# A vision tower on one core: a new order of steps for the score passes, and tokens 4p+t at partition p

## Chip, cores and metric

The kernel runs on one core of a Trainium2 chip. The metric is the device time of the one launch in microseconds (us), the median of several runs.

## What is computed

Eight images (batches) of 512 tokens with 64 channels of two kinds (`ecg`, `pcg`). Three blocks follow one another:

```python
# block 1: four small attentions (query and key of 8 numbers, value of 64), two used per half
def _attn(q, k, v, scale):
    scores = jnp.einsum('bld,bmd->blm', q, k) / scale
    w = jax.nn.softmax(scores, axis=-1)
    return jnp.einsum('blm,bmd->bld', w, v)
ecg_out = qkv_ecg_inter + alpha * qkv_ecg_intra
pcg_out = qkv_pcg_inter + gamma * qkv_pcg_intra
h = jnp.concatenate([ecg_out, pcg_out], axis=-1)              # 8 x 512 x 128
h = jnp.concatenate([broadcast(cls_tok), h], axis=1)           # one class token ahead of each image
# block 2: eight heads with sigmoid in place of softmax, on the normalised h
logits = jnp.einsum('bhid,bhjd->bhij', q + rel_content_bias, k)
h = h + jnp.einsum('bhij,bhjd->bhid', jax.nn.sigmoid(logits), v)
# block 3: each token to the 2 best of 8 experts (128 -> 512 -> 128, relu), weighted by softmax shares
h = h + _moe_forward(_layernorm(h), Wr, br, W1, b1, W2, b2)
```

The order of the tokens within an image matters for none of the sums. It matters only where they are read in (the input lies as 128 channels x 512 tokens per image) and where they are written out.

## The kernel before

**Steps and the plan.** The work is cut into named steps, each of which has instructions on several engines: `max` (a pair of score rows), `exp`, `tanh`, `fu` and so on. The function `plan` makes one list of all 1,089 steps, `PLAN`, and every engine walks this same list and issues its part of each step. So the list sets the order on every engine's queue at once, and an engine that has to wait in one step keeps all its later steps waiting. `plan` builds streams (the token steps of an image, its head steps, its routing steps, the expert tiles), spreads each stream over a span of rounds (`SPANS`) in proportion to the lengths in `LENGTH` and `LONG`, and `weave` merges them by due time. The numbers of these tables are not used for anything but the order.

**A round.** In round b the PE works on three things at once: the token steps of image b+1 (block 1), the head steps of image b (block 2), the routing of image b-1. From round 3 on the expert tiles (block 3) come in between; `SHARE` says how many up to the end of which round. In this text a round begins with step `tk`, whose three matmuls stand at L1121 to L1123.

**Token steps** (image b+1): `k`, `q` (L1139, L1143) project the tokens to keys and queries, `v` (L1146) to values. Then come eight `max` steps, the score passes: two score matmuls (L1155) into two banks of W, the row maximum on DVE (L924), and exp on ACT with the sum taken along (L627, twice, in place). `neg`, `shift` and `rcp` turn these into shifts of the queries and reciprocals of the sums. Eight `exp` steps compute the scores the other way round (L1169, exp on ACT L621), `av` multiplies them by the values (L1220), `ot`, `norm`, `ln1`, `xT`, `xp` bring the result, normalised, to the heads.

**Head steps** (image b): sixteen `tanh` steps (six matmuls L1198 into two banks of W, one tanh of 128x1024 on ACT, L635) and eight `use` steps (L1210), which read the result of two `tanh` each; `qp` and `kp` project queries and keys; `mix` (L1227 to L1229) adds the heads' result to the stream.

**Routing** (`mid`, `lnb`, `yT`, `logits`, `topa` to `topd`, `rank`, `pos`): small DVE work between a few matmuls; `pos` makes GpSimd scatter the rows to the experts' lists in DRAM (Xs). `scha` to `schd` compute which expert the next tiles of 128 rows belong to.

**Expert tiles:** `ft` transposes a tile (L1250), `fu` and `fy` are eight matmuls each (L1258, L1263) with relu on ACT (L690) between and a scatter of the result to Z by GpSimd behind (L598). Step `ldw` loads a tile's weights (578 KB, L467), `ldr` its rows, both on SP. `kept` loads seven experts' weights for the end (L480). 72 tiles are needed; tile 49 and those after it can begin only when the last image is routed, its rows are scattered, and `blanks` has filled the lists' ends (L474).

**Banks.** W has six PSUM banks, given out in the order of the list, one or two to a step (`W_SLOTS`). A step may write its banks when the steps that had them before have been read. So the list also says which earlier step each matmul waits for.

**The end.** When all rows are in Z, SP loads 512 KB per image (L510), DVE adds twice (L1062, L1063), ACT stores 256 KB per image (L697). Before, partition p holds the tokens 128t+p, so that one partition's part of an image is four pieces of 1 KB in Z and four of 512 B in the output.

## Time and profile before

| | us |
|---|---|
| median of 3 runs | 796.84 (796.75 to 800.13) |
| the profiled execution | 796.51 |
| its span | 794.6 |
| PE busy | 667.7 |
| ACT busy | 448.5 |
| DVE busy | 386.6 |
| granted TensorE clock, mean | 0.881 of full speed |

The profile is one execution. Its pages give times in us from the start of the span. PE is the TensorE, PEld its weight load, ACT the ScalarE, DVE the VectorE, POOL the GpSimd; SPq and ACTq are the DMA issues of SyncE and ScalarE. In brackets behind an instruction stands how long its engine was idle just before it and what ended that. A clock of 1.00 is 2.4 GHz, one of 0.50 is 1.2 GHz. The `tk` steps of the rounds 0 to 7 start at 67.9, 131.7, 203.8, 275.0, 356.8, 438.6, 520.5 and 602.4 us.

### The profile page before, as it was taken

The page shows a single profiled execution, that of the slowest core. Times are in us where ns is not written, and L with a number is a line of the kernel's source. Part 1 is how long each engine was busy: PE and PEld are TensorE (multiplying, and loading weights), DVE is VectorE, ACT ScalarE, POOL GpSimd, SP SyncE. Part 2 cuts the span into 40 slices and gives each one's busy share as a digit, 9 for nine tenths or more (in the row PEclk, how much of TensorE's full clock was granted, in tenths as well). Part 3 has the DMA queues.
Part 4 walks back from the last instruction along what each step waited for, and adds up shares of the span by engine and source line. Part 5 has one row for each costly group of instructions (what it writes and reads, how often), then busy time and mean ns, then how long its engine had stood idle before and what let it go on. Part 6 is the DMA issues. An engine that isn't in the chain of part 4 may idle for free.

```text
span 794.6 us, 12681 instructions
## 1 busy us (share of the span) xinstructions
PE 667.7 (84%) x3950; PEld 410.2 (52%) x3950; DVE 386.6 (49%) x1187; ACT 448.5 (56%) x907; POOL 168.5 (21%) x202
## 2 busy tenths in 40 slices
PE   5776799699879989998899889997999999778850
PEld 3624334344543355456545645564547667668750
DVE  3516604842555375447553755366435552543325
ACT  2442875666477566755766576647665665225430
POOL 2000000003103110421042103210222353364330
PEclk8577799789959996999599959995999999989995
DMA  8400000000000610322032112221133447845949
GB/s 229 120 0 15 0 1 1 14 1 28 14 1 18 211 52 8 91 83 72 15 90 81 55 36 67 75 71 37 47 91 105 126 129 253 330 144 167 292 149 307
DMA packets 41903, 72.02 MB, mean 91 GB/s; under 512 B 7092, under 2 KB 27102, under 8 KB 41840
## 3 DMA queue, kind: packets, MB, share of 16 engines
q1 hardware_dynamic: 33184, 60.64, 25.4%
q0 software_dynamic: 4416, 8.48, 3.0%
q10 hardware_dynamic: 4240, 2.10, 0.9%
q8 instruction: 33, 0.54, 0.3%
q14 instruction: 30, 0.25, 0.1%
HBM read 60.03 MB, written 16.42 MB: 96 GB/s over the span
## 4 chain that ended last, share of the span: by engine, by line
PE 57%; issue 14%; DVE 13%; ACT 9%; DMA 3%; POOL 3%; SPq 1%; DVEq 0%; POOLq 0%; ACTq 0%
PE W L1198 10%; PE W L1258 8%; PE W L1263 8%; PE AC L1210 7%; ACT W L627 6%; PE Y L1220 5%; DVE nm L924 3%; PE W L1121 3%; POOL Xs L561 2%; PE W L1123 2%; PE W L1122 2%; PE W L1169 2%; PE W L1239 2%; DVE qk L985 1%; PE W L1250 1%
## 5 line engine op out<-in xcount | busy, mean ns | idle before, releaser
L635 ACT ACTIVATE te<-W 128x1024 f32<-128x1024 f32 x128 | 130.3, 1026 | 66.4 <-PE W L1198 65.5
L1198 PE MATMUL W<-qk 64*128 64x512 f32 x768 | 133.4, 459 | 10.8 <-ACT W L627 9.5
L598 POOL DMA_INDIRECT Z<-ys,fr x72 | 71.4, 992 | 221.8 <-DVE ys L1051 204.1
L690 ACT ACTIVATE hs<-W,fw 128x128 f32<-128x128 f32 x260 | 74.2, 371 | 74.4 <-PE W L1258 73.5
L627 ACT ACTIVATE W<-W,nm 128x512 f32<-128x512 f32 x128 | 84.6, 663 | 32.3 <-DVE nm L924 31.7
L1198 PEld LDWEIGHTS W<-qk 64*128 64x128 f32 x768 | 69.2, 201 | 58.3 <-issue 30.0
L1258 PE MATMUL W<-fx,fw 128*128 128x128 f32 x520 | 77.2, 295 | 11.5 <-issue 8.5
L561 POOL DMA_INDIRECT Xs<-rows,posu x64 | 61.6, 963 | 117.3 <-DVE posu L765 99.9
L924 DVE TENSOR_REDUCE nm<-W 128x2 f32<-128x1024 f32 x64 | 76.2, 1220 | 15.1 <-PE W L1155 14.4
L1258 PEld LDWEIGHTS W<-fx,fw 128*128 128x128 f32 x520 | 68.9, 204 | 27.9 <-issue 26.3
L1210 PE MATMUL AC<-te,vz 128*32 128x512 f32 x512 | 73.1, 645 | 3.8 <-ACT te L635 3.1
L621 ACT ACTIVATE xe<-W 128x1024 f32<-128x1024 f32 x64 | 63.5, 1027 | 20.4 <-PE W L1169 20.4
L1263 PE MATMUL W<-fw,hs 128*128 128x128 f32 x520 | 74.1, 287 | 0.9 <-ACT hs L690 0.9
L1263 PEld LDWEIGHTS W<-fw,hs 128*128 128x128 f32 x520 | 65.4, 197 | 14.4 <-issue 12.8
L1155 PE MATMUL W<-kz,qs 32*128 32x512 f32 x128 | 43.6, 688 | 28.4 <-ACT W L627 23.8
L1049 DVE TENSOR_TENSOR ys<-W,fw 128x128 f32<-128x128 f32 x65 | 18.8, 290 | 99.5 <-PE W L1263 93.0
L531 POOL TENSOR_TENSOR sm<-sm,con 128x4 f32<-128x4 f32 x16 | 16.6, 1036 | 236.2 <-DVE sm L720 236.2
L1220 PE MATMUL Y<-xe,v 128*64 128x512 f32 x256 | 65.8, 623 | 0.6 <-ACT xe L621 0.4
L985 DVE SCALAR_TENSOR_TENSOR qk<-W,bias,qk 128x512 fp32r<-128x512 f32 x32 | 23.9, 747 | 49.9 <-ACT qk L675 49.9
L949 DVE TENSOR_TENSOR x<-W,den 128x256 f32<-128x256 f32 x16 | 6.8, 425 | 77.3 <-PE W L1175 64.5
L1155 PEld LDWEIGHTS W<-kz,qs 32*128 32x128 f32 x128 | 17.2, 251 | 52.7 <-ACT W L627 39.1
L675 ACT ACTIVATE qk<-W,bias 128x512 fp32r<-128x512 f32 x32 | 22.1, 691 | 19.9 <-PE W L1123 19.8
(237 smaller groups left out, 952.7 us busy)
## 6 DMA issues: line engine op xcount, KB each, us to landing
fw<-fwd SPq DMA_DIRECT2D x65, 578.0 KB, 4.0
fr<-Xs SPq DMA_DIRECT2D x72, 65.0 KB, 2.6
fwd<-in_w SPq DMA_DIRECT2D x2, 2048.0 KB, 15.1
qk<-Z SPq DMA_DIRECT2D x8, 512.0 KB, 7.5
qk<-fwd SPq DMA_DIRECT2D x7, 578.0 KB, 8.2
xin<-in_xT SPq DMA_DIRECT2D x8, 256.0 KB, 2.7
out<-te ACTq DMA_DIRECT2D x8, 256.0 KB, 4.7
Z<-ys,fr POOLq DMA_INDIRECT x72, 3.6
```

The costliest lines, as they stand in the source:

```text
L561: g.indirect_dma_start(Xs, bass.IndirectOffsetOnAxis(ap=posu[:, k, t:t + 1], axis=0), rows[:, k, t, :], None).then_inc(xs_done[n], 16)
L598: g.indirect_dma_start(Z, bass.IndirectOffsetOnAxis(ap=fr[:, i % RBUF, P:P + 1].bitcast(U32), axis=0), ys[:, i % YBUF, :], None, bounds_ch ...
L621: a.activation(xe[:, at:at + 2, :], W[:, slot(s):slot(s) + 2, :], ACT.Exp).then_inc(w_read[slot(s)], 1)
L627: ins = a.activation(W[:, slot(s, r), :], W[:, slot(s, r), :], ACT.Exp, bias=nm[:, t, c0:c0 + 1], accum_out=den[:, t, k, r:r + 1])
L635: a.activation(te[:, at:at + 2, :], W[:, slot(s):slot(s) + 2, :], ACT.Tanh, scale=0.5 * float(DK) ** -0.5).then_inc(w_read[slot(s)], 1)
L690: ins = a.activation(hs[:, i % 2, f, :], W[:, slot(s), tile(f)], ACT.Relu, bias=weights_of(i)[:, FW_B1 + f:FW_B1 + f + 1])
L924: v.tensor_reduce(nm[:, t, c0:c0 + ROWS + 1:ROWS], W[:, slot(s):slot(s) + 2, :], AX_X, ALU.max, negate=True).then_inc(max_ready, 1)
L1198: ins = mm(W[:, slot(s, r), :], kp[head, j, tile(t)], qp[head, j, :], start=part == 0, stop=part == 2)
L1210: ins = mm(AC[band, :], vz[:, n % 2, t, H // HALVES * k + j, :], te[:, (4 * group + j) % TRING, :], start=t == 0, stop=t == LT - 1)
L1220: ins = mm(Y[r * C:(r + 1) * C, :], v1[:, t * ATT + 2 * k + r, :], xe[:, (2 * pair + r) % XRING, :], start=t == 0, stop=t == LT - 1)
L1258: ins = mm(w[:, tile(f)], weights_of(i)[:, f * P:(f + 1) * P], fx[:, i % 2, :], start=True, stop=True)
L1263: ins = mm(w[:, 0:D], hs[:, i % 2, f, :], weights_of(i)[:, FW_W2 + f * P:FW_W2 + (f + 1) * P], start=f == 0, stop=f == FB - 1)
```

## The change

1. **Tables of the plan.** `LENGTH`, `LONG`, `SPANS` and `SHARE` get new numbers, which changes the order of the steps on all engines. For example:

```diff
-SPANS = {'proj': (-0.036, 0.496), 'heads': (0.205, 1.029), 'tokens': (0.03, 0.972), 'route': (1.06, 1.619), 'experts':
-         (-0.04, 0.961), 'class': (-0.78, -0.041), 'last route': (0.127, 0.361), 'last gap': (-0.034, 0.529)}
-SHARE = [0, 6, 12, 18, 24, 36]
+SPANS = {'proj': (-0.036, 0.519), 'heads': (0.205, 1.029), 'tokens': (0.055, 0.972), 'route': (1.06, 1.539), 'experts':
+         (-0.04, 1.114), 'class': (-0.658, -0.109), 'last route': (0.127, 0.363), 'last gap': (0.05, 0.556)}
+SHARE = [0, 5, 11, 17, 23, 36]
```

2. **Tokens.** Partition p now holds the tokens 4p to 4p+3 of an image. The input tile `xin` is loaded as before and read through a view in which neighbouring columns are 16 bytes apart; the loads from Z and the stores to the output take one piece of 4 KB or 2 KB per partition; the token numbers in the constants follow.

```diff
+        xv = xin[:].rearrange("d (p t) -> d t p", t=LT)
-                        src = Z[2 * L * i:2 * L * (i + 1), :].rearrange("(t p s) d -> p t s d", p=P, s=2)
+                        src = Z[2 * L * i:2 * L * (i + 1), :].rearrange("(p t s) d -> p t s d", p=P, s=2)
-                        dst = A["out"][i, 1:L + 1, :].rearrange("(t p) d -> p t d", p=P)
+                        dst = A["out"][i, 1:L + 1, :].rearrange("(p t) d -> p t d", p=P)
-                    mm(w, wqk[:, P:2 * P], xin[:], start=True, stop=True).then_inc(w_ready, 1)
+                    mm(w, wqk[:, P:2 * P], xv, start=True, stop=True).then_inc(w_ready, 1)
-                    mm(w, wqk[:, 0:P], xin[:], start=True, stop=True).then_inc(w_ready, 1)
+                    mm(w, wqk[:, 0:P], xv, start=True, stop=True).then_inc(w_ready, 1)
-                        ins = mm(w[:, k * ATT * C:(k + 1) * ATT * C], xin[:, tile(2 * i + k)], wv[:], start=True, stop=True)
+                        ins = mm(w[:, k * ATT * C:(k + 1) * ATT * C], xv[:, 2 * i + k, :], wv[:], start=True, stop=True)
```

3. **Waits at `rcp`.** DVE waited for each of the eight `max` steps, now for the last one on each bank.

```diff
+def last_of(steps):
+    return {W_SLOT[s]: s for s in steps}.values()
-                    for k in range(2 * LT):
-                        wait_read(dve, ("max", k, n))
+                    for k in last_of([("max", k, n) for k in range(2 * LT)]):
+                        wait_read(dve, k)
```

The lines of the new kernel stand 8 further down (L1155 becomes L1163).

**The order, place 1.** PE in round 5, from the first score pass to the first `use`. Before (L1155 score passes, L1234 `yT`, L1263 `fy`, L1198 `tanh`, L1239 `logits`, L1250 `ft`, L1210 `use`; W is the banks):

```order
L1155 MATMUL W<-kz,qs 128x512 x2
L1234 MATMUL W<-con,rows 128x128 x4
L1263 MATMUL W<-fw,hs 128x128 x4
L1155 MATMUL W<-kz,qs 128x512 x4
L1198 MATMUL W<-qk 128x512 x6
L1155 MATMUL W<-kz,qs 128x512 x6
L1239 MATMUL W<-wr,yT 128x8 x4
L1155 MATMUL W<-kz,qs 128x512 x4
L1198 MATMUL W<-qk 128x512 x6
L1250 MATMUL W<-con,fr 128x128
L1198 MATMUL W<-qk 128x512 x6
L1210 MATMUL AC<-te,vz 32x512 x4
```

The same place after, from `yT` on (L1242 is `yT`, L1206 `tanh`, L1163 score passes, L1271 `fy`, L1247 `logits`, L1218 `use`):

```order
L1242 MATMUL W<-con,rows 128x128 x4
L1206 MATMUL W<-qk 128x512 x6
L1163 MATMUL W<-kz,qs 128x512 x4
L1271 MATMUL W<-fw,hs 128x128 x4
L1247 MATMUL W<-wr,yT 128x8 x4
L1163 MATMUL W<-kz,qs 128x512 x6
L1206 MATMUL W<-qk 128x512 x6
L1163 MATMUL W<-kz,qs 128x512 x6
L1206 MATMUL W<-qk 128x512 x6
L1218 MATMUL AC<-te,vz 32x512 x4
```

`tanh` 0 has moved ahead of the first score pass, `tanh` 1 between the fifth and the sixth, and the `ft` behind the `use`. On DVE `topa` has moved between the seventh and the eighth row maximum. By the banks, `tanh` 2 waited for the eighth score pass to be read, and now waits for the sixth.

**Place 2.** PE at the end of round 4, up to the `tk` of round 5 (L1180 is `xT`, L1121 the first of `tk`). Before:

```order
L1263 MATMUL W<-fw,hs 128x128 x4
L1210 MATMUL AC<-te,vz 32x512 x4
L1180 MATMUL W<-con,x 128x128 x4
L1198 MATMUL W<-qk 128x512 x6
L1250 MATMUL W<-con,fr 128x128
L1121 MATMUL W<-xh,rreph 128x512
```

After (L1188 is `xT`, L1271 `fy`, L1258 `ft`, L1129 the first of `tk`):

```order
L1218 MATMUL AC<-te,vz 32x512 x4
L1188 MATMUL W<-con,x 128x128 x4
L1271 MATMUL W<-fw,hs 128x128 x4
L1206 MATMUL W<-qk 128x512 x6
L1258 MATMUL W<-con,fr 128x128
L1129 MATMUL W<-xh,rreph 128x512
```

A `fy` that stood ahead of `xT` now stands behind it. It is so at the end of rounds 3 to 6.

**Place 3.** PE behind the last `use` of round 7, up to `mix` of the last image (L1227). Before:

```order
L1210 MATMUL AC<-te,vz 32x512 x4
L1250 MATMUL W<-con,fr 128x128
L1258 MATMUL W<-fx,fw 128x128 x4
L1250 MATMUL W<-con,fr 128x128
L1258 MATMUL W<-fx,fw 128x128 x4
L1263 MATMUL W<-fw,hs 128x128 x4
L1250 MATMUL W<-con,fr 128x128
L1258 MATMUL W<-fx,fw 128x128 x4
L1263 MATMUL W<-fw,hs 128x128 x4
L1250 MATMUL W<-con,fr 128x128
L1258 MATMUL W<-fx,fw 128x128 x4
L1263 MATMUL W<-fw,hs 128x128 x4
```

After (L1266 is `fu`, L1271 `fy`, L1258 `ft`):

```order
L1218 MATMUL AC<-te,vz 32x512 x4
L1266 MATMUL W<-fx,fw 128x128 x4
L1271 MATMUL W<-fw,hs 128x128 x4
L1258 MATMUL W<-con,fr 128x128 x2
L1271 MATMUL W<-fw,hs 128x128 x4
L1266 MATMUL W<-fx,fw 128x128 x4
L1258 MATMUL W<-con,fr 128x128
L1266 MATMUL W<-fx,fw 128x128 x4
L1271 MATMUL W<-fw,hs 128x128 x4
L1258 MATMUL W<-con,fr 128x128
```

By then 37 `ft`, 36 `fu` and 36 `fy` were done before, and 36, 35 and 34 are now (counted up to that `use`): round 3 has five tiles in place of six, and the work is made up for behind round 7.

## Rows read from the trace of the kernel before

**Rows 1.** Page, part 4: the chain that ended last, by engine.
```profile
PE 57%; issue 14%; DVE 13%; ACT 9%; DMA 3%; POOL 3%; SPq 1%; DVEq 0%; POOLq 0%; ACTq 0%
```

**Rows 2.** Busy time by stretch of round 5: length, PE, PEld, DVE, ACT, POOL, clock, DMA, GB/s.
```profile
458.00:475.00 17.00, 14.11 (x54) 7.57 (x53) 9.37 (x19) 12.30 (x32) 0.05 (x1) 0.51 0.11 38
475.00:518.00 43.00, 42.61 (x272) 22.63 (x272) 19.55 (x77) 28.35 (x44) 13.39 (x14) 1.00 0.26 75
```

**Rows 3.** Timeline of PE in round 5, score passes: start, duration, instruction, [idle before it].
```profile
452.24 0.49 PE L1155 MATMUL W<-kz,qs 32*128 32x512 f32 x2
453.43 0.66 PE L1234 MATMUL W<-con,rows 128*128 128x128 f32 x4 [0.69 <-DVE qk L985]
...
457.32 0.49 PE L1155 MATMUL W<-kz,qs 32*128 32x512 f32 x2 [1.71 <-ACT W L627]
...
460.70 1.70 PE L1155 MATMUL W<-kz,qs 32*128 32x512 f32 x4 [0.76 <-ACT W L627]
...
469.65 1.65 PE L1198 MATMUL W<-qk 64*128 64x512 f32 x6 [0.91 <-ACT W L627]
471.23 1.94 PE L1210 MATMUL AC<-te,vz 128*32 128x512 f32 x8
```

**Rows 4.** Timeline of ACT in the same stretch.
```profile
455.73 0.66 ACT L627 ACTIVATE W<-W,nm 128x512 f32<-128x512 f32 x1 [2.41 <-DVE nm L924]
...
459.11 0.66 ACT L627 ACTIVATE W<-W,nm 128x512 f32<-128x512 f32 x1
...
460.45 1.02 ACT L635 ACTIVATE te<-W 128x1024 f32<-128x1024 f32 x1
...
469.43 1.03 ACT L635 ACTIVATE te<-W 128x1024 f32<-128x1024 f32 x1
471.34 1.02 ACT L635 ACTIVATE te<-W 128x1024 f32<-128x1024 f32 x1 [0.87 <-PE W L1198]
```

**Rows 5.** Timeline of DVE there: the first row maximum.
```profile
454.49 1.21 DVE L924 TENSOR_REDUCE nm<-W 128x2 f32<-128x1024 f32 x1
```

**Rows 6.** Timeline of PE, end of round 5: `tk` of round 6.
```profile
520.50 0.47 PE L1121 MATMUL W<-xh,rreph 128*128 128x512 f32 x1 [0.97 <-DVE xl L966]
```

**Rows 7.** The chain in order of time, one `fu` of round 5: start, length.
```profile
509.61 1.09 PE W L1258 x8
```

**Rows 8.** Timeline between round 7 and tile 49, all engines.
```profile
665.90 1.06 PE L1210 MATMUL AC<-te,vz 128*32 128x512 f32 x8 [0.95 <-ACT te L635]
...
669.98 3.89 SPq L480 DMA_DIRECT2D qk<-fwd  x7
...
682.02 0.63 PE L1234 MATMUL W<-con,rows 128*128 128x128 f32 x4 [2.91 <-DVE rows L724]
...
686.73 1.80 PE L1258 MATMUL W<-fx,fw 128*128 128x128 f32 x8 [1.18 <-issue]
...
698.16 8.41 SPq L474 DMA_DIRECT2D Xs<-blank  x8
...
711.26 0.45 PE L1250 MATMUL W<-con,fr 128*128 128x128 f32 x1 [2.99 <-DMA fr<-Xs]
```

**Rows 9.** Busy time by stretch: weight loads of 4.6 KB pieces; loads and stores at the end.
```profile
673.00:685.00 12.00, 9.09 (x81) 8.85 (x81) 5.45 (x25) 4.01 (x13) 4.96 (x8) 1.00 1.02 400
775.00:789.00 14.00, 0.00 (x0) 0.00 (x0) 8.40 (x13) 0.00 (x0) 0.00 (x0) 0.50 1.10 360
```

**Rows 10.** Timeline of PE, start of round 5: `tk`, then `k` and `v`.
```profile
438.95 0.39 PE L1122 MATMUL W<-xl,rreph 128*128 128x512 f32 x1
439.17 0.39 PE L1123 MATMUL W<-xh,rrepl 128*128 128x512 f32 x1
...
441.35 1.02 PE L1139 MATMUL W<-xin,wqk 128*128 128x512 f32 x2
...
448.02 1.02 PE L1146 MATMUL W<-wv,xin 128*128 128x256 f32 x4
```

**Rows 11.** Timeline of PEld, eight weight loads of one `fy`.
```profile
763.95 0.97 PEld L1263 LDWEIGHTS W<-fw,hs 128*128 128x128 f32 x8
```

More of the change, by code:

```diff
@@ L90, in constants @@
         at = R_ID + k * (B * LT + 1)
-        c[:, at:at + B * LT + 1] = 2 * (P * np.arange(B * LT + 1)[None, :] + p[:, None]) + k
+        t = np.arange(B * LT)[None, :]
+        c[:, at:at + B * LT] = 2 * (L * (t // LT) + LT * p[:, None] + t % LT) + k
+        c[:, at + B * LT] = 2 * (L * B + p) + k
     c[:, R_NOWHERE] = NOWHERE
@@ L127 @@
 CLASS = parse("cls0 clp0 cls1 cls2 clp2 cls3 clp3 cls4 cls5 clp5 cls6")
-LENGTH = {'k': 2.5, 'q': 2.0, 'v': 3.6, 'max': 0.56, 'neg': 2.5, 'shift': 5.5, 'rcp': 0.9, 'exp': 1.8, 'av': 1.2, 'ot': 0.0,
-          'norm': 3.0, 'ln1': 5.0, 'xT': 3.0, 'xp': 2.55, 'tk': 1.01, 'tq': 0.85, 'qp': 0.7, 'kp': 1.0, 'tanh': 2.54, 'use':
-          3.3, 'at': 0.0, 'mix': 1.55, 'mid': 3.0, 'lnb': 4.0, 'yT': 2.55, 'logits': 4.0, 'topa': 2.5, 'topb': 2.5, 'topc':
-          5.0, 'topd': 2.84, 'rank': 2.0, 'pos': 1.5, 'scha': 1.5, 'schb': 1.27, 'schc': 1.5, 'schd': 1.5, 'cls': 4.2,
-          'clp': 1.21, 'setup': 1.88, 'ft': 2.69, 'fu': 2.2, 'fy': 4.2}
@@ L133 @@
-LONG = {('v', 1): 3.0, ('max', 7): 4.0, ('av', 0): 0.0, ('av', 2): 0.0, ('av', 4): 0.0, ('av', 6): 0.2, ('av', 7): 3.0,
-        ('tanh', 2): 0.0, ('tanh', 4): 0.0, ('tanh', 8): 0.2, ('tanh', 10): 0.14, ('tanh', 12): 0.0, ('tanh', 14): 0.2,
-        ('kp', 1): 3.4, ('v', 2): 4.32, ('v', 7): 0.28, ('exp', 0): 3.3, ('exp', 2): 1.53, ('qp', 6): 9.92}
-SPANS = {'proj': (-0.036, 0.496), 'heads': (0.205, 1.029), 'tokens': (0.03, 0.972), 'route': (1.06, 1.619), 'experts':
-         (-0.04, 0.961), 'class': (-0.78, -0.041), 'last route': (0.127, 0.361), 'last gap': (-0.034, 0.529)}
@@ L138 @@
-SHARE = [0, 6, 12, 18, 24, 36]
+LENGTH = {'k': 2.5, 'q': 2.0, 'v': 3.6, 'max': 0.56, 'neg': 2.5, 'shift': 5.5, 'rcp': 1.1, 'exp': 2.32, 'av': 1.04, 'ot':
+          0.0, 'norm': 3.0, 'ln1': 5.0, 'xT': 3.0, 'xp': 3.06, 'tk': 1.01, 'tq': 0.85, 'qp': 0.7, 'kp': 1.0, 'tanh': 2.85,
+          'use': 3.3, 'at': 0.0, 'mix': 1.55, 'mid': 3.0, 'lnb': 4.0, 'yT': 2.55, 'logits': 2.38, 'topa': 2.12, 'topb':
+          2.33, 'topc': 5.0, 'topd': 2.19, 'rank': 2.4, 'pos': 1.25, 'scha': 0.52, 'schb': 1.08, 'schc': 1.27, 'schd': 0.9,
+          'cls': 3.77, 'clp': 0.52, 'setup': 0.74, 'ft': 2.69, 'fu': 2.07, 'fy': 4.2}
@@ new lines @@
+LONG = {('v', 1): 4.0, ('max', 7): 3.6, ('av', 0): 0.0, ('av', 2): 0.0, ('av', 4): 0.0, ('av', 6): 0.2, ('av', 7): 3.0,
+        ('tanh', 2): 0.14, ('tanh', 4): 0.0, ('tanh', 8): 0.17, ('tanh', 10): 0.39, ('tanh', 12): 0.0, ('tanh', 14): 0.2,
+        ('kp', 1): 3.4, ('v', 2): 3.6, ('v', 7): 0.0, ('exp', 0): 3.3, ('exp', 2): 1.53, ('qp', 6): 40.28, ('tanh', 1):
+        4.19, ('v', 5): 0.77, ('v', 3): 0.5, ('v', 4): 1.1}
+SPANS = {'proj': (-0.036, 0.519), 'heads': (0.205, 1.029), 'tokens': (0.055, 0.972), 'route': (1.06, 1.539), 'experts':
+         (-0.04, 1.114), 'class': (-0.658, -0.109), 'last route': (0.127, 0.363), 'last gap': (0.05, 0.556)}
```

## The prediction, made before the changed kernel was run

> **What bounds the kernel now.** I read the shares of the chain that ended last first: PE carries 57% of it, and 14% is issue time, DVE 13%, ACT 9% [rows 1]. So the PE decides most of the span, but not all of it, and the question is where it is held up. The busy time by stretch answers that. In the second half of round 5, from 475 to 518 us, PE is busy 42.61 of 43 us at the full clock: nothing can be won there but by taking work away [rows 2]. In the 17 us ahead of it the granted clock is 0.51 of full, so nearly all of that stretch runs at 1.2 GHz, and PE still has idle time [rows 2]. This is the stretch of the score passes, and it comes in each of the rounds 0 to 6.
>
> The timeline shows how it goes. The first score pass is at 452.24, the first `use` at 471.23: 18.99 us [rows 3]. Between them PE waits 0.69 us for DVE, then 1.71, 0.76 and 0.91 us for ACT, with some smaller waits besides [rows 3]. ACT, for which it waits, does the exp of the eight passes at 1.34 us each (459.11 to 460.45) and two `tanh` of 1.02 us inside the stretch or at its end, and it begins late: it sat idle 2.41 us until DVE had the first row maximum, which began at 454.49 [rows 4, 5]. DVE had come to it late because of the normalisation, the copies of `v` and the projections queued ahead. At the end, `tanh` 2 starts only at 469.65, after waiting for the eighth pass to be read, and takes 1.65 us at the low clock, while ACT sits idle 0.87 us for it [rows 3, 4]. So in this stretch ACT ends last, after a late start, and PE runs out of things it is allowed to do.
>
> **The score stretch (the order, place 1).** Three steps change their place. `yT` and `tanh` 0 go ahead of the first pass: PE has them ready while DVE is still at its queue, and ACT can do `tanh` 0 in the 2.41 us in which it was idle. `tanh` 1 goes between the fifth and the sixth pass, which costs ACT the same there but leaves nothing of it behind the eighth. And `tanh` 2 has banks that are free after the sixth pass, so PE does it while ACT is still at the seventh. I walk through it with the durations of before: `yT` 0.6, `tanh` 0 0.9, one pass 0.5, one row maximum 1.21 [rows 5], then on ACT six pairs of 1.34, one `tanh` of 1.02 and about 0.9 us for the small exp of `logits` and a hole where `fy` and `logits` take a pair of banks, which makes 10.0; then `tanh` 2 at the low clock, 1.65. Together 14.9 us up to the first `use`, against 18.99 now; 0.3 us of the difference is the `ft` that moved behind. That leaves 3.8 us a round, which is the upper bound. The lower bound: only `tanh` 0 gets out of ACT's way (1.02 us), and half of that is lost again since DVE, with the eight maxima at 1.21 us each and now the `topa` operations between the last two, is close to being the bound itself: 0.5 us. The middle is 2.15; I take 2.0, a little under it, because the low clock stays with the stretch and a hole in the ring of banks costs at once. Seven rounds have the stretch (in rounds 0 and 2 `tanh` 2 waited for the seventh pass and not the eighth, else it is alike): **14.0 us gained**, 3.5 to 26.6.
>
> **The end of the rounds (place 2).** PE waits 0.97 us for DVE before `tk` [rows 6]. In rounds 3 to 6 a `fy` of 1.09 us, the length of such a block [rows 7], now stands behind `xT` and covers it. At most 0.97 x 4 = 3.9 us; I take 0.7 each, **2.8 us gained**, since the steps ahead of `xT` lose a cover that they had.
>
> **The tile that moves (place 3).** One `ft` (0.3), one `fu` and two `fy` (1.09 each) leave the part up to the last `use` of round 7: 3.6 us, and the 0.95 us for which that `use` waited for ACT is covered by the `fu` and `fy` ahead of it [rows 8]: 4.5 us earlier. Behind it the work comes back. SP issued `kept` 3.0 us after that `use` ended (669.98 against 666.96), held up by the scatter of an earlier tile; 4 MB of weights are then ahead of all later ones, and the `fu` at 686.73 waited 1.18 us for the first of them [rows 8]. The `fy` on whose scatter SP waits now stands directly ahead of the `use`, so `kept` starts about 2 us later after it, and the first weights behind it are needed by a tile two places earlier. By the positions in the list PE reaches that `fu` some 17 us after the `use` and gets the weights at 19.7 + 2 = 21.7. The routing's `topa` stands behind this tile's `fy` on DVE. About 4.5 us are lost there and about 1.1 won back, because `topc` no longer stands behind a `fy`: tile 49, which started at 711.26 after the blanks and the scatter [rows 8], comes 3.4 us later counted from the `use`. One `fu` and one `fy` more, 1.8 us as they follow each other there, are left behind tile 49. Sum: -4.5 + 3.4 + 1.8 = **0.7 us lost**; bounds 4.6 gained (the weights are in time and the routing 1.9 us shorter) and 3.6 lost. The 2.91 us for which `yT` waited [rows 8] hide two of the blocks.
>
> **The layout of the tokens, at the end.** From 775 to 789 us the DMA engines are fully busy and move 360 GB/s; with weights in pieces of 4.6 KB they move 400 [rows 9]. 6.3 MB of loads and stores take 17.5 us at 360 and 15.7 at 400: **1.7 us gained**. At the busy share of 1.10, instead of 1.02, it would be 431 GB/s and 2.9 us gained; at the other end nothing, if not the pieces but the memory is the limit. By the Trainium skill it would be nothing: "DMA: Bandwidth & Descriptors", Specifications, has transfers of 512 B and more at line rate, and 512 B is what the stores have now; the sum would be 1.7 us higher.
>
> **The layout of the tokens, at the start.** `k`, `q` and `v` now read `xin` with a step of 16 bytes. No row shows such a read. The nearest rows: a matmul on this 4-byte data of the `tk` kind starts 0.22 us after the last one (438.95, 439.17), while `k` takes 0.43 us for each of its two passes of the same 512 columns (1.02 us for two, pipelined) [rows 10]. So the same path gives 4-byte columns twice as fast as `k` asks for them, and a read at half the rate costs nothing. The weight loads of `v` have the same room: eight follow at 0.11 us [rows 11], and `v` needs one in 0.21 (1.02 us for four) [rows 10]. At a quarter of the rate `k` and `q` would take 4 x 0.43 = 1.7 us more an image, `v` 8 x (0.44 - 0.21) = 1.9: 3.6 x 8 = 28.6 us. I take **nothing**, nearest to the rows, and keep 0 to 28.6. The Trainium skill speaks against the change here: "Advanced Engine Details and Errata", SBUF Cachelines, says that full speed needs accesses to fall on the same 16-byte line, at least two in a row, and that a new line at every access is penalised. It gives no size for it.
>
> **The waits at `rcp`.** Five waits fewer on DVE, for passes long read when it comes there; DVE is 19.55 of 43 us busy in that part [rows 2]: nothing.
>
> **Sum.** -14.0 - 2.8 + 0.7 - 1.7 = -17.8. The profiled execution took 796.51, so 778.7; the median of the runs is 0.3 above that execution: **779.0 us**.
>
> **Rivals.** A: the stretch gives its upper bound, 3.8 us in each round; for it speaks that nothing in the walk but the ring's hole is a guess; 796.8 - 26.6 - 2.8 + 0.7 - 1.7 = 766.4. B: DVE takes the place of ACT in the stretch, 0.5 us a round; for it speaks that DVE holds eight maxima of 1.21 us and the routing there, against it that the waits in the stretch name ACT [rows 3]; 796.8 - 3.5 - 2.8 + 0.7 - 1.7 = 789.5. C: the order does nothing, as PE is later held up by what it did not do here: the stretch ends earlier and `exp` or `ot` waits instead; against it speaks that PE is 99% busy behind the stretch [rows 2]; only the tile and the end are left, 795.8. D, the other side: the step of 16 bytes brings the reads down to a quarter of the rate, 28.6 us on PE at the start of each round, where nothing covers it: 779.0 + 28.6 = 807.6. From 17.8 / 8 = 2.2 us an image it decides. It speaks for it that no row shows such a read, against it the twofold room.
>
> **How the numbers follow.** Forecast 0.59, A 0.10, B 0.13, C 0.09, D 0.09. About 0.5%, 4 us, is what a measurement of this kernel can tell from no change. Faster by more: forecast, A and B, 0.82; within: C, 0.09; slower: D, 0.09. The range of 767 to 796 leaves out A's end and D, 0.19; it holds the bounds of the stretch but for the last us, and C.
>
> **What would show it.** Right: PE's wait before `tanh` 2 is gone, ACT's idle time before the first pass is filled by a `tanh`, the steady rounds go from 81.8 us to about 79, `tk` waits no longer, `k` starts its second pass 0.43 us after the first, and the end from the first load of Z is 2 us shorter. Wrong: `k` and `q` at twice their time (D); the waits in the stretch name DVE (B); rounds as long as before (C); the time from the last `use` to tile 49 far from 44.3 + 3.4 us.

## The result

The changed kernel takes 788.92 us (median of 4 runs, 786.14 to 791.34), the kernel before 796.80 on the same chip: a ratio of 0.9895, 95% interval 0.9848 to 0.9942. It is faster by 7.9 us, and the forecast was 17.8. The profiled execution took 791.34 us with a span of 788.4 (before: 796.51 and 794.6), so the profiles differ by 6.2 us of span.

The shares of the chain that ended last, as in [rows 1]:

```profile
PE 63%; issue 14%; DVE 9%; ACT 7%; DMA 3%; POOL 3%; SPq 1%; POOLq 0%; DVEq 0%; ACTq 0%
```

DVE and ACT hold less of it, PE more: the rounds are closer to PE's own work. Busy time by stretch of round 5 (length, PE, PEld, DVE, ACT, POOL, clock, DMA share, GB/s), as in [rows 2]:

```profile
445.00:451.50 6.50, 5.23 (x35) 3.52 (x34) 5.55 (x11) 5.87 (x16) 0.98 (x4) 1.00 0.16 43
451.50:463.00 11.50, 8.85 (x34) 4.05 (x35) 8.20 (x17) 10.20 (x26) 0.53 (x1) 0.57 0.21 63
...
463.00:505.00 42.00, 41.86 (x263) 21.72 (x263) 18.36 (x73) 28.64 (x44) 12.35 (x13) 1.00 0.21 63
```

The granted clock is 0.50 (1.2 GHz) for 10.3 us, from 453.1 to 463.4, where it was for 17.1, from 458.3 to 475.4. Timeline of PE in it, as in [rows 3], with the `tk` at both ends of the round (start, duration, instruction, [idle before it and what ended that]):

```profile
428.90 0.47 PE L1129 MATMUL W<-xh,rreph 128*128 128x512 f32 x1
...
445.37 0.60 PE L1242 MATMUL W<-con,rows 128*128 128x128 f32 x4
445.89 0.96 PE L1206 MATMUL W<-qk 64*128 64x512 f32 x6
446.78 1.05 PE L1163 MATMUL W<-kz,qs 32*128 32x512 f32 x4
...
458.74 1.65 PE L1206 MATMUL W<-qk 64*128 64x512 f32 x6 [0.78 <-ACT W L635]
460.32 1.93 PE L1218 MATMUL AC<-te,vz 128*32 128x512 f32 x8
...
507.34 0.48 PE L1129 MATMUL W<-xh,rreph 128*128 128x512 f32 x1
```

and of ACT, as in [rows 4] (L643 is the `tanh`, L635 the exp of the passes):

```profile
446.89 1.07 ACT L643 ACTIVATE te<-W 128x1024 f32<-128x1024 f32 x1
448.59 0.66 ACT L635 ACTIVATE W<-W,nm 128x512 f32<-128x512 f32 x1 [0.62 <-DVE nm L932]
```

From `yT` to the first `use` it is 460.32 - 445.37 = 14.95 us; the walk in the prediction had 14.9. ACT's idle time before the first pass fell from 2.41 to 0.62 us, a `tanh` stands in it, and `tk` waits for nothing (0.97 in [rows 6]; in the changed kernel 0.97 is left in round 3, 0.70 in round 4, nothing from round 5 on). A steady round takes 78.44 us in place of 81.86. But `k`, as in [rows 10]:

```profile
432.58 1.96 PE L1147 MATMUL W<-xin,wqk 128*128 128x512 f32 x2
433.51 1.26 PE L1129 MATMUL W<-xh,wqh 128*128 128x512 f32 x1
```

Its two passes take 1.96 us where they took 1.02, 0.94 more, and those of `q` the same. So the new order gains more than the 3.4 us a round that are seen, and gives some of it back for the step of 16 bytes.

Between round 7 and tile 49, as in [rows 8] (all engines; L1247 is `logits`, L1266 `fu`, L461 a load of rows, L475 one of weights, L606 the scatter of a tile's result; L488 is `kept`, L482 the blanks, L879 the DVE operation that gives the blanks their rows):

```profile
649.58 1.06 PE L1218 MATMUL AC<-te,vz 128*32 128x512 f32 x8
...
656.43 4.46 SPq L488 DMA_DIRECT2D qk<-fwd  x7
...
666.69 1.03 PE L1247 MATMUL W<-wr,yT 128*128 128x8 f32 x8 [0.66 <-ACT yT L689]
672.27 2.04 PE L1266 MATMUL W<-fx,fw 128*128 128x128 f32 x8 [4.55 <-issue]
...
681.29 0.96 POOL L606 DMA_INDIRECT Z<-ys,fr  x1 [2.87 <-DVE ys L1059]
681.83 0.38 PE L1252 MATMUL W<-am,con 128*128 128x32 f32 x2 [0.82 <-DVE pre L1030]
...
685.47 0.31 DVE L879 CAST beyond<-sd 1x8 uint32<-1x8 f32 x1
686.25 0.33 SPq L461 DMA_DIRECT2D fr<-Xs  x1
687.36 1.45 SPq L475 DMA_DIRECT2D fw<-fwd  x2
689.71 8.33 SPq L482 DMA_DIRECT2D Xs<-blank  x8
...
703.36 0.45 PE L1258 MATMUL W<-con,fr 128*128 128x128 f32 x1 [5.16 <-DMA fr<-Xs]
```

The same three steps before (`logits`, `rank`, the rows of the blanks):

```profile
683.42 1.03 PE L1239 MATMUL W<-wr,yT 128*128 128x8 f32 x8
...
693.54 0.38 PE L1244 MATMUL W<-am,con 128*128 128x32 f32 x2 [1.26 <-DVE pre L1022]
...
697.10 0.30 DVE L871 CAST beyond<-sd 1x8 uint32<-1x8 f32 x1
```

From the start of the last `use` to tile 49 it is 53.8 us, and was 45.4. Two holds are to be seen. The `fu` behind `logits` waits 4.55 us, since its weights stand behind the 4 MB of `kept`; `rank` (L1252) then comes 15.1 us behind `logits`, where it came 10.1. And the blanks begin 3.9 us after their rows are known (685.78), where it was 0.8, since SP stood at a load of rows (686.25) that waited for a scatter. SP's waits for the scatters of tiles at its loads of rows, from 640 to 705 us (total us, times, longest):

```profile
SPq L460 <- DMA Z<-ys,fr: 15.6, 7, 4.0
```

The loads and stores at the end, as in [rows 9], and the loads from Z:

```profile
770.00:784.00 14.00, 0.00 (x0) 0.00 (x0) 9.06 (x14) 0.00 (x0) 0.00 (x0) 0.50 0.98 373
```

```profile
767.57 3.87 SPq L518 DMA_DIRECT2D qk<-Z  x8
```

They move 373 GB/s at a share of 0.98, before 360 at 1.10. From the first load of Z to the end of the span it is 20.83 us; before it was 22.28, from this row:

```profile
772.32 7.24 SPq L510 DMA_DIRECT2D qk<-Z  x8
```

So where did the time go? The `tk` of round 7, before and after:

```profile
602.38 0.47 PE L1121 MATMUL W<-xh,rreph 128*128 128x512 f32 x1 [0.97 <-DVE xl L966]
```

```profile
585.89 0.47 PE L1129 MATMUL W<-xh,rreph 128*128 128x512 f32 x1
```

Up to there the changed kernel is 16.5 us ahead, though its round 0 began 1.1 us later (69.00 against 67.87). The way from there to the last `use` adds 0.2, the gap 8.4, the tiles 49 to 71 3.1, and the end takes 1.45 off: 6.2 us are left.

### The profile page after: what moved, and what is told of

It reads as the page before. It is cut to its first block, busy times and chain, and to the rows that moved or that the text cites. A ratio compares the mean times of both kernels' runs of the same rounds, so it can differ in the third digit from the quotient of the medians.

```text
span 788.4 us, 12669 instructions
## 1 busy us (share of the span) xinstructions
PE 672.7 (85%) x3950; PEld 411.7 (52%) x3950; DVE 388.1 (49%) x1187; ACT 451.1 (57%) x907; POOL 169.0 (21%) x202
## 4 chain that ended last, share of the span: by engine, by line
PE 63%; issue 14%; DVE 9%; ACT 7%; DMA 3%; POOL 3%; SPq 1%; POOLq 0%; DVEq 0%; ACTq 0%
PE W L1206 12%; PE W L1266 8%; PE W L1271 7%; PE AC L1218 7%; PE Y L1228 5%; ACT W L635 4%; DVE nm L932 3%; PE W L1129 3%; PE W L1131 2%; PE W L1130 2%; POOL Xs L569 2%; PE W L1177 2%; PE W L1147 2%; PE W L1154 2%; PE W L1151 2%
## 5 line engine op out<-in xcount | busy, mean ns | idle before, releaser
L643 ACT ACTIVATE te<-W 128x1024 f32<-128x1024 f32 x128 | 131.5, 1031 | 47.6 <-PE W L1206 46.0
L1206 PE MATMUL W<-qk 64*128 64x512 f32 x768 | 132.6, 454 | 14.0 <-ACT W L635 12.2
L606 POOL DMA_INDIRECT Z<-ys,fr x72 | 72.0, 1000 | 231.6 <-DVE ys L1059 219.2
L1206 PEld LDWEIGHTS W<-qk 64*128 64x128 f32 x768 | 68.8, 200 | 53.2 <-issue 21.1
L635 ACT ACTIVATE W<-W,nm 128x512 f32<-128x512 f32 x128 | 84.8, 668 | 16.2 <-DVE nm L932 15.6
L1266 PE MATMUL W<-fx,fw 128*128 128x128 f32 x520 | 77.2, 295 | 15.6 <-issue 12.2
L629 ACT ACTIVATE xe<-W 128x1024 f32<-128x1024 f32 x64 | 65.1, 1030 | 34.4 <-PE W L1177 34.4
L932 DVE TENSOR_REDUCE nm<-W 128x2 f32<-128x1024 f32 x64 | 75.9, 1223 | 14.9 <-PE W L1163 13.9
L1266 PEld LDWEIGHTS W<-fx,fw 128*128 128x128 f32 x520 | 68.5, 204 | 27.2 <-issue 26.1
L1271 PE MATMUL W<-fw,hs 128*128 128x128 f32 x520 | 74.3, 289 | 2.5 <-ACT hs L698 1.1
L1218 PE MATMUL AC<-te,vz 128*32 128x512 f32 x512 | 74.3, 654 | 2.3 <-ACT te L643 2.3
L1271 PEld LDWEIGHTS W<-fw,hs 128*128 128x128 f32 x520 | 67.5, 202 | 10.6 <-issue 7.5
L1228 PE MATMUL Y<-xe,v 128*64 128x512 f32 x256 | 64.2, 621 | 0.5 <-ACT xe L629 0.4
L1163 PE MATMUL W<-kz,qs 32*128 32x512 f32 x128 | 38.3, 643 | 21.1 <-ACT W L635 18.4
L1163 PEld LDWEIGHTS W<-kz,qs 32*128 32x128 f32 x128 | 15.5, 235 | 43.3 <-ACT W L635 30.4
L1050 DVE COPY fx<-W 128x128 f32<-128x128 f32 x72 | 20.6, 287 | 34.5 <-PE W L1258 33.8
L1177 PE MATMUL W<-qs,kz 32*128 32x512 f32 x128 | 29.7, 510 | 2.5 <-DVE cc L822 1.2
## 6 DMA issues: line engine op xcount, KB each, us to landing
fwd<-in_w SPq DMA_DIRECT2D x2, 2048.0 KB, 15.1
```

Source lines behind the costliest of these rows:

```text
L606: g.indirect_dma_start(Z, bass.IndirectOffsetOnAxis(ap=fr[:, i % RBUF, P:P + 1].bitcast(U32), axis=0), ys[:, i % YBUF, :], None, bounds_ch ...
L629: a.activation(xe[:, at:at + 2, :], W[:, slot(s):slot(s) + 2, :], ACT.Exp).then_inc(w_read[slot(s)], 1)
L635: ins = a.activation(W[:, slot(s, r), :], W[:, slot(s, r), :], ACT.Exp, bias=nm[:, t, c0:c0 + 1], accum_out=den[:, t, k, r:r + 1])
L643: a.activation(te[:, at:at + 2, :], W[:, slot(s):slot(s) + 2, :], ACT.Tanh, scale=0.5 * float(DK) ** -0.5).then_inc(w_read[slot(s)], 1)
L932: v.tensor_reduce(nm[:, t, c0:c0 + ROWS + 1:ROWS], W[:, slot(s):slot(s) + 2, :], AX_X, ALU.max, negate=True).then_inc(max_ready, 1)
L1206: ins = mm(W[:, slot(s, r), :], kp[head, j, tile(t)], qp[head, j, :], start=part == 0, stop=part == 2)
```

## The experiments

Each ratio is to runs of the kernel before on the same chip, with its 95% interval. Two theories are tested. **S**: the step of 16 bytes is paid for on the PE's path. **Q**: what makes the gap long is SP, which stands at loads of rows and so comes late to `kept` and to the blanks.

**The tokens alone.** The kernel before with part 2 of the change:

```diff
+        xv = xin[:].rearrange("d (p t) -> d t p", t=LT)
...
-                    mm(w, wqk[:, P:2 * P], xin[:], start=True, stop=True).then_inc(w_ready, 1)
+                    mm(w, wqk[:, P:2 * P], xv, start=True, stop=True).then_inc(w_ready, 1)
```

> The kernel before, with the tokens at 4p+t and nothing else of the change. In the trace of the changed kernel the two passes of k take 1.96 us where they took 1.02, and those of q the same, v 0.92 a step where it took 0.87. Theory S (the step of 16 bytes is paid on the PE's path): 2 x 0.94 + 2 x 0.05 = 2.0 us an image, 7 to 8 images, 14 to 16 us more, less 1.4 us at the end (its stretch of loads and stores is that much shorter): 796.8 + 13.5 = 810, between 808 and 812. Rival H (the longer passes are hidden, since PE waits for DVE before the second score pass anyway): 795.4 to 800. What the prediction said: 795.1.

811.60 us, ratio 1.0171 (1.0144 to 1.0197): 13.6 us slower, within S. By the `tk` of round 7 it is 14.4 us behind (616.75 against 602.38), and its end, from the first load of Z, is 1.15 us shorter than before.

**The order alone.** The changed kernel with the tokens as they were.

> The changed kernel with the tokens as they were (128t+p, contiguous reads): the new tables and the waits at rcp alone. Theory S: the rounds get 2.0 us shorter each than in the changed kernel, 7 of them, and the end 1.4 us longer: 788.9 - 14 + 1.4 = 776.3, between 774 and 779; steady rounds of 76.3 us in place of 78.4. Rival H: 788.9 + 1.4 = 790.

776.17 us, ratio 0.9718 (0.9691 to 0.9744): 21.9 us faster, as S says. The change therefore is a gain of 21.9 and a loss of 13.6, and these add up to the 7.9 measured within 0.4 us, closer than the intervals of about 2 us each promise. The `tk` of round 7 stands at 576.17, so the step costs 9.7 us up to there in the new order (10.3 counted from the `tk` of round 0, which stands at 69.62 here), less than the 14.4 in the old one; why it is less was not tried. Behind this `tk`, where no read with a step is left, the changed kernel loses another 3.8 us against this one: 1.6 in round 7, where its granted clock is 0.89 from 600 to 615 and here 1.00 in the same part (590.3 to 605.3), 1.0 in the gap and 1.3 in the tiles. The gap is long here too, 52.8 us: that is the order's doing.

**The same order of tokens, made by DVE.** Only the queries need the new order, since the sums over keys don't depend on theirs. PE reads contiguously, DVE writes the queries anew:

```diff
-                    v.scalar_tensor_tensor(qs[:], trnd[:], con[:, C_MQ:C_MQ + 1], W[:, slot(s), :], ALU.mult,
+                    by_place = lambda a: a.rearrange("d (p t) -> d t p", t=LT)
+                    v.scalar_tensor_tensor(qs[:].rearrange("d (t p) -> d t p", t=LT), by_place(trnd[:]),
+                                           con[:, C_MQ:C_MQ + 1], by_place(W[:, slot(s), :]), ALU.mult,
                                            ALU.add).then_inc(w_read[slot(s)], 1)
```

> The changed kernel, but k, q and v read the input contiguously, and the order 4p+t is made by DVE where it writes the queries (it reads its two inputs in the new order there); keys and values stay in the old order, which their sums allow. The end has the large pieces. Theory S: 788.9 - 14 = 775, if DVE's operation is no longer than its 0.6 us or so; if DVE is as much slower by such a step as PE was (twice), 0.6 us a round at most comes back: 775 to 779. Rival H: 789.

776.35 us, ratio 0.9728 (0.9697 to 0.9758): S again. The group of the operation that writes the queries, from the list of groups (count, busy, mean ns, idle before), first here and then in the kernel with the order alone:

```profile
L921 DVE SCALAR_TENSOR_TENSOR qs<-trnd,con,W 128x512 fp32r<-128x512 f32 x8 | 9.2, 1149 | 1.9 <-ACT trnd L661 1.9
```

```profile
L918 DVE SCALAR_TENSOR_TENSOR qs<-trnd,con,W 128x512 fp32r<-128x512 f32 x8 | 6.0, 744 | 2.0 <-ACT trnd L659 1.9
```

DVE pays 0.40 us an image for the same step, and the time is that of the order alone, so here it is off the path that sets the end. The shorter end (20.3 us from the first load of Z, 22.1 with the order alone) doesn't show in the medians, whose runs spread over 3 us.

**What the price hangs on.** The order alone, with keys and values read in a step of 8 bytes:

```diff
+        xv = xin[:].rearrange("d (p t) -> d t p", t=2)
...
-                        ins = mm(w[:, k * ATT * C:(k + 1) * ATT * C], xin[:, tile(2 * i + k)], wv[:], start=True, stop=True)
+                        ins = mm(w[:, k * ATT * C:(k + 1) * ATT * C], xv[:, i, tile(k)], wv[:], start=True, stop=True)
```

> The new order on the old tokens, where keys and values alone read the input with a step of 8 bytes (tokens 2p and 2p+1 in two halves; the queries and the output stay as they were). It is to show what the price of the step hangs on. Theory L (a read is slow when each element falls into another 16 bytes than the one before): two neighbours share 16 bytes here, k takes 1.02 us for its two passes as with contiguous columns, 776 us. Theory N (any step costs): k takes 1.96 us as with the step of 16 bytes, half of the price comes back, 783. Between them: k at 1.3 to 1.6 us.

776.90 us (one run). The passes of `k` by its line (count: ns least/median/most, first and last start), in this kernel, the changed one and the one before:

```profile
L1145 PE MATMUL W<-xin,wqk x16: 610/612/1193, 7.8 to 499.6; 128*128 128x512 f32 x16
```

```profile
L1147 PE MATMUL W<-xin,wqk x16: 1057/1077/1217, 7.6 to 511.9; 128*128 128x512 f32 x16
```

```profile
L1139 PE MATMUL W<-xin,wqk x16: 590/592/1193, 7.3 to 523.6; 128*128 128x512 f32 x16
```

A step of 8 bytes costs 20 ns a pass, one of 16 bytes 485: theory L. It is what the Trainium skill says in "Advanced Engine Details and Errata", SBUF Cachelines, that full speed wants at least two accesses in a row on the same 16-byte line. The size, which that section doesn't give, is here 0.47 us on a pass that starts 0.43 us after the one before it: about half the rate. Other steps were not tried.

This is so at 2.4 GHz. In round 0, where the granted clock is 0.50 in both kernels, `k` takes 1.91 us before (at 70.57) and 1.99 in the changed kernel (at 71.69). So with the step two passes take 1.96 to 1.99 us at either clock, and at 1.2 GHz contiguous reads are hardly faster.

**The stretch alone.** The kernel before, where in rounds 0 to 6 the steps from the first pass to the first `use` are put in the new order:

```diff
+        new = pick("yT") + [t0] + passes[:2] + pick("fy", "ldw", "ldr") + pick("logits") + passes[2:5] + [t1] + passes[5:]
+        new += [t2, part[-1]] + pick("ft")
```

> The kernel before, and in rounds 0 to 6 only the steps between the first score pass and the first use put in the changed kernel's order: yT and tanh 0 ahead of the first pass, fy and logits behind the second, tanh 1 behind the fifth, tanh 2 behind the eighth, ft behind the use. The routing on DVE and all else stay. What the prediction said of this term: 2.0 us a round, 796.8 - 14.0 = 783. Theory U (its upper bound is the true size, since the time from yT to use was 14.95 us in round 5 of the changed kernel, as in the walk): in the run of the new order on the old tokens the part from tk to the first use was shorter by 1.1, 3.1 and 2.3 us in rounds 0 to 2 and by 3.0 with 0.6 us more tile work in it in round 4; 6.5 + 4 x 3.6 = 21: 776, between 774 and 779. Rival B (DVE bound): 793.

781.31 us, ratio 0.9779 (0.9731 to 0.9827): between the forecast's 783 and U's 776, and the runs spread too much to tell them apart. The trace does. PE's `tk` of round 7 here, and with the order alone:

```profile
582.38 0.47 PE L1137 MATMUL W<-xh,rreph 128*128 128x512 f32 x1 [0.97 <-DVE xl L982]
```

```profile
576.17 0.47 PE L1126 MATMUL W<-xh,rreph 128*128 128x512 f32 x1
```

It comes 20.0 us earlier than before, 0.6 of it ahead of round 0: 3.5 to 3.8 us in each of the rounds 3 to 6, and 1.0, 2.5 and 1.6 in the rounds 0 to 2, 19.4 together. Why the rounds 0 to 2 give less was not tried. The wait of 0.97 us at `tk` is still there; with the whole new order it is gone. From the `tk` of round 0 (67.28 here, 69.62 with the order alone) to that of round 7 the two kernels differ by 8.5 us. In the rounds 3 to 6 it is 7.0, of which 3.6 are the tile's work that moved (one `ft`, one `fu` and two `fy` by their lengths before); 3.4 are left for the ends of the rounds, and the wait at `tk`, 0.70 us in round 4 and nothing in the rounds 5 to 7, is 3.2 us shorter in all. The other 1.5 us lie in the rounds 0 to 2 and belong to the rest of the new order, or to the waits at `rcp`.

**`kept` later, `kept` earlier.** Two tries on the gap, each on the changed kernel: the seven loads behind the rows of tile 46, or behind the last `tanh`.

```diff
-        if s == ("use", LT * HALVES - 1, B - 1):
+        if s == ("tanh", LT * PAIRS - 1, B - 1):
             out.append(("kept", 0, B))
```

> The changed kernel with the seven loads of kept moved back in the list, from behind the last use to behind the rows of tile 46. In the changed kernel a fu waited 4.55 us for weights that stood behind these 4 MB, the routing stood behind it, and the blanks began 4 us after their rows were known, since SP was late. Theory G (the loads of kept hold up the gap): the wait of 4.55 us goes, the time from logits to rank falls from 15.1 to about 10 us, the blanks begin within 1.5 us of their rows; tile 49 begins 5 to 8.5 us earlier: 780.5 to 784. Rival W (the weights of tile 49 and later are now the late ones, or the scatter of the rows is): tile 49 begins at most 2 us earlier, 787 to 790.

> The changed kernel with the seven loads of kept moved forward in the list, from behind the last use to behind the last tanh, past the loads of one tile (its weights and rows). In the changed kernel they were issued 6.85 us after the start of the last use, since the rows before them waited for a scatter; here they can go about 2 us before it, some 9 us earlier. Theory G (what makes the gap long is that 4 MB lie ahead of the weights that PE needs next, and that SP then comes late to the blanks): the fu behind logits gets its weights before PE is there (9 us earlier against a wait of 4.55), logits to rank takes 10 us, SP is at the blanks before their rows are known, rank to tile 49 takes 18 us: tile 49 comes 5 + 3.5 = 8.5 us earlier, 780.5 us, between 779 and 784. Rival W (the 4 MB then stop the weights of the tiles ahead of mix, and PE waits there): 786 to 790.

785.71 us, ratio 0.9849 (0.9825 to 0.9873), and 786.93, ratio 0.9842 (0.9794 to 0.9889): 2 to 3 us of the 5 to 8.5 that were expected. Tile 49 comes 50.9 and 52.7 us after the last `use`, in place of 53.8. Timelines of the gap, `kept` later and then earlier:

```profile
675.27 0.38 PE L1252 MATMUL W<-am,con 128*128 128x32 f32 x2 [1.57 <-DVE pre L1030]
...
678.90 0.31 DVE L879 CAST beyond<-sd 1x8 uint32<-1x8 f32 x1
...
685.47 8.09 SPq L482 DMA_DIRECT2D Xs<-blank  x8
```

```profile
666.84 2.05 PE L1266 MATMUL W<-fx,fw 128*128 128x128 f32 x8 [4.96 <-issue]
...
684.63 0.25 DVE L879 CAST beyond<-sd 1x8 uint32<-1x8 f32 x1
...
688.91 8.44 SPq L482 DMA_DIRECT2D Xs<-blank  x8
```

With `kept` later, `rank` comes 9.9 us behind `logits`, as before the change; but the blanks are 6.3 us late: SP issues `kept` from 669.55 on, and the loads of rows that stand behind it wait for scatters and come late in their turn. With `kept` earlier, its issue still waited for a load of rows (650.81 in place of 656.43), and the wait for weights only moved ahead of `yT`; the blanks are 4.0 us late. So the first hold is `kept`, as the expectations had it; but moving it alone gives little, as the second, SP's lateness at the blanks, stays. Both theories G and W are half right, and Q was formed from this.

**`kept` earlier and DVE's order of tokens in one.**

> The order 4p+t made by DVE (all reads of the input contiguous) and the loads of kept behind the last tanh, in one kernel. Theories S and G add: 776.4 - 8.5 = 768, between 766 and 772. Rival (the gap is bound by something else once the rounds are shorter): 774 to 777.

774.67 us, ratio 0.9699 (0.9649 to 0.9749): the rival's 774 to 777. Its blanks are 4.0 us late too.

**Ten row tiles.** The list of steps stays as it is, but the ring of row tiles has ten places in place of eight, so that a load of rows waits for a scatter two tiles further back:

```diff
-FBUF, RBUF, YBUF = 6, 8, 4
+FBUF, RBUF, YBUF = 6, 10, 4
...
-        while rows < min(known, done + RBUF) or weights < min(known, NT if kept(weights) else done + FBUF):
+        while rows < min(known, done + RBUF - 2) or weights < min(known, NT if kept(weights) else done + FBUF):
```

> The changed kernel with ten row tiles in place of eight, in the same order: each load of rows waits for the scatter of the tile ten places earlier, two tiles further back than before, so that SP need not stand until a fresh scatter has landed. Theory Q (SP's queue makes the gap long: kept is issued 6.85 us after the start of the last use and the blanks 4 us after their rows are known, both since SP stands at a load of rows): kept goes some 4.5 us earlier, the fu behind logits waits under 1 us in place of 4.55, the blanks begin within 1 us of their rows, rank to tile 49 takes 18 us in place of 21.5; tile 49 comes 7 to 8 us earlier: 781 us, between 779 and 783. Rival R (it is the DMA traffic itself, 4 MB and the weights together, that is late): tile 49 comes at most 3 us earlier, 786 to 789.

776.90 us, ratio 0.9725 (0.9680 to 0.9770): 12 us faster than the changed kernel (on another chip), more than Q expected. Its gap:

```profile
652.44 3.94 SPq L488 DMA_DIRECT2D qk<-fwd  x7
...
670.12 2.05 PE L1266 MATMUL W<-fx,fw 128*128 128x128 f32 x8 [2.18 <-issue]
...
683.32 0.31 DVE L879 CAST beyond<-sd 1x8 uint32<-1x8 f32 x1
...
685.84 8.25 SPq L482 DMA_DIRECT2D Xs<-blank  x8
...
698.61 0.45 PE L1258 MATMUL W<-con,fr 128*128 128x128 f32 x1 [5.34 <-DMA fr<-Xs]
```

`kept` goes 2.6 us after the start of the last `use` (649.80) and not 6.85, the `fu` waits 2.2 us and not 4.55, the blanks are 2.2 us late and not 3.9: tile 49 comes 48.8 us after the last `use`, 5.0 less. That is Q's mechanism at two thirds of its size. SP's waits for scatters are gone from this part; what holds it now are the loads of weights, which wait until an `fy` has been read:

```profile
SPq L473 <- DVE ys L1057: 17.0, 6, 6.2
```

The rest of the gain was not expected: 7.3 us behind tile 49. PE's waits from tile 49 to the last, in the changed kernel and here (total us, times, longest):

```profile
PE W L1266 <- issue: 7.6, 11, 1.2
```

```profile
PE W L1266 <- issue: 3.1, 4, 1.1
```

There too SP stands at loads of rows (10.4 us in 11 waits in the changed kernel, 3.4 in 4 here), and the weights behind them come late.

**Ten row tiles, and DVE's order of tokens.**

> The ten row tiles, and the order 4p+t made by DVE with all reads of the input contiguous. Theories S and Q add: 776.4 - 8 = 768.5, between 766 and 771. Rival R: 774 to 776.

766.08 us, ratio 0.9589 (0.9543 to 0.9634): S and Q add, and this version beats both kernels, the one before by 31.7 us on the same chip.

**The gap in the order of before.** As the last one, but behind the last `use` the steps follow each other as in the kernel before.

> As the kernel with ten row tiles and the order made by DVE, but behind the last use the steps stand in the order of the kernel before (the tile's work that is left over there comes first: 3.6 us), and the loads of kept stand two tiles further back. If the order of the gap is what costs (kernel before: 45.4 us from the last use to tile 49): 45.4 + 3.6 = 49 us or a little less, tile 49 at 636.7 + 49 = 685.7, 57 us for the rest of the tiles and 25.5 behind: 768 and with the 2.7 us around the span 771. If with ten row tiles either order does: the same time as that kernel within 2 us.

766.10 us, ratio 0.9594 (0.9548 to 0.9640): no difference. Once SP waits for scatters no more, the order of the gap (with the place of `kept`, which moved too) is worth nothing that can be measured.

**Ten row tiles in the kernel before.**

> The kernel before with ten row tiles in place of eight, in its own order, nothing else. With ten row tiles the changed kernel became 12.0 us shorter: 5.0 between the last use and tile 49, 7.3 in the tiles behind it. This run tells how much of that was there to be had without the change. If the hold at the end of the tiles is the kernel's own (before, PE waited 7.3 us for weights there, after 7.6): 4 to 7 us there, and nearly nothing in the gap, where PE waited 1.18 us for weights and the blanks began 0.8 us after their rows were known: 790 to 793. If the change brought both: 795 to 797.

789.78 us, ratio 0.9897 (0.9855 to 0.9939): 7.5 us faster. In the trace 2.5 of it lie in the gap and 5.0 in the tiles behind, where PE waits 2.8 us for weights in place of 7.3; in the changed kernel the ten row tiles gave 5.0 and 7.3. So about 7.5 of the 12 us were there to be had without the change. That the other 4.5 are what its order had made worse fits the gap, but is no more than the intervals of the two times.

## Why the prediction was wrong

The forecast was 779.0 and the time is 788.9, inside the range, with less than half the gain. It lies inside by luck: the step of 16 bytes and the gap cost more than was said, and the stretch gave more. Rival B's 789.5 is met by the same luck, since its mechanism did not come: the waits in the stretch still name ACT.

| term | forecast | measured, us | from |
|---|---|---|---|
| start, up to `tk` of round 0 | | +1.1 | the changed kernel |
| step of 16 bytes | 0 | +10.3 | order alone, `tk` of round 0 to 7 |
| score stretch | -14.0 | -19.4 | stretch alone, `tk` of round 0 to 7 |
| ends of the rounds | -2.8 | -3.4 | between the two, rounds 3 to 6, less 3.6 |
| rest of the order, with the waits at `rcp` | 0 | -1.5 | between the two, rounds 0 to 2 |
| tile: up to the last `use` | -4.5 | -3.4 | 3.6 by block lengths, +0.2 in round 7 |
| tile: gap | +3.4 | +8.4 | the changed kernel |
| tile: behind tile 49 | +1.8 | +3.1 | the changed kernel |
| the end | -1.7 | -1.45 | the changed kernel |

Each row is a difference of single traces. The `tk` of round 0 alone stands between 67.3 and 69.6 us in them, so a row is known to a us or two. Together they are -6.2.

**The step that failed: "I take nothing, nearest to the rows".** The inference was from `tk`, whose columns follow at twice `k`'s pace, that the way by which PE reads has room for half the rate. The rows showed no such thing: `tk` and `k` differ in more than the pace of reading (the operands of `tk` are declared F32R, those of `k` F32), and no row had a read with a step. The runs show the price at once: `k` at 1.96 us for two passes, 0.94 more; 13.6 us in the old order with the shorter end already taken off. That is rival D's mechanism for `k` and `q`: D gave them 1.7 us an image, and they cost 1.9. Its other 1.9, for `v`, did not come: the weight loads of `v` had room, as the prediction said, and 0.06 us a step were lost (1.08 us for four passes, 1.02 before). So the whole is half of D's 28.6. D needed 2.2 us an image to turn the sum; it is 2.0 in the old order, and in the new one the step ate about half of what the stretch gave. What the prediction cites from the Trainium skill against the change ("Advanced Engine Details and Errata", SBUF Cachelines) was borne out, and the bound should have weighed more than a chance of 0.09.

**The stretch was undersized.** The mechanism was right and so was the walk: 14.9 us from `yT` to `use` were worked out, 14.95 measured. The mistake was to take 2.0, a little under the middle of the bounds, where the walk gave 3.8: the low clock and the hole in the ring of banks, named as reasons, were in the walk already. In the rounds 3 to 6 nearly rival A's size came; in the rounds 0 to 2 less than half, so A's 26.6 as a whole did not. The low clock did not stay with the stretch in full either: its time at 0.50 in round 5 fell from 17.1 to 10.3 us. How much of the gain is the clock's was not tried.

**The gap.** What was forecast of it came: `kept` went 2.8 us later after the last `use` (forecast 2), and the `fu` behind `logits` waited 4.55 us (forecast 4.5). But the wait is not all that it cost. The routing's `topb` stands on DVE behind the `fy` that follows this `fu`, and by then the granted clock was 0.50 (668.4 to 678.4), so that the `fu` and the `fy` took 2.04 and 1.91 us: `topb` began 9.9 us after `logits`, before 2.8. From `topb` to `rank` 2.1 us were won back (1.1 were forecast), so `logits` to `rank` took 5.0 more, not 3.4. And it was not seen that the blanks stand in the same queue: SP reached them 3.9 us after their rows were known, and `rank` to tile 49 took 3.8 us more. The prediction had counted what SP's lateness does to `kept` and not what it does to the step behind it on that queue. That both come from SP's waits for scatters is shown by the ten row tiles, where these waits are gone, up to 2.2 us of late blanks that stay; there SP waits at weights, which was not tried by itself.

**The rest.** The ends of the rounds and the end came near the forecast. At the end the forecast's reason was the size of the pieces, where by the Trainium skill ("DMA: Bandwidth & Descriptors", Specifications, line rate from 512 B on) nothing would be won. The traces speak against that rule: from the first load of Z to the end it is 20.3 to 21.1 us in the nine kernels with large pieces and 22.1 to 23.5 in the five with small ones, and for each unit of busy share the DMA engines move 381 GB/s (373 at 0.98) where they moved 327 (360 at 1.10). How much of the gain is theirs and how much SP's issues, which take half the time, was not tried. Of the signs named for right, the steady round of 78.44 us (forecast about 79) is luck again: with the order alone it is 76.1 to 77.3, and the step of 16 bytes fills it up. PE's wait before `tanh` 2 was said to be gone; it is 0.78 us long (0.91 before), only it starts two passes earlier. Of the signs named for wrong, `k` at about twice its time and the gap far from 47.7 us came. The waits at `rcp` were not run alone.

## What to carry to other kernels

A read pattern that no row of the profile shows deserves a kernel of its own before anything is built on it; and a change of several parts can hide 22 us of gain behind 14 of loss. When a step is found late on a queue, follow the queue to its next steps: `kept`, the blanks and the last tiles' weights all stood behind the same loads of rows, and two more places in a ring were worth more than moving `kept` or any order of the gap. Where a layout has to change, look for the engine off the path: the same step that cost PE 13.6 us cost DVE 0.4 us an image and the kernel nothing that could be measured.

## What the runs showed of the hardware that was not expected

- PE's reads of 4-byte columns at 2.4 GHz: a step of 8 bytes is nearly free (612 ns a pass against 592), one of 16 bytes halves the rate (1077 ns, and 0.94 us more for two passes). At 1.2 GHz the step of 16 bytes costs next to nothing (1.99 us for two passes against 1.91).
- DVE slows as well, by half: 744 to 1149 ns for 128x512 with two inputs read in steps of 16 bytes, one of them from PSUM.
- With pieces four times as large SP issued the eight loads of Z in 3.87 us and not 7.24.
- In the changed kernel's stretch the clock was still 1.00 (2.4 GHz) up to 453.1, with PE busy 5.23 of the 6.5 us up to 451.5 and 0.63 of the 1.6 behind; then it was 0.50 up to 463.4, with PE busy 8.62 of 10.3 us; before it was 0.50 for 17.1 us. The stretch is shorter, and most of what is left of it runs at 1.2 GHz.
- PE's wait in the gap cost twice: while it stood idle for 4.55 us the granted clock fell to 0.50, and the `fu` behind it took 2.04 us (1.06 at 1.00, ten us later).
